# A four-block attention chain on one core: masked keys and values on VectorE, one product for the router's sum, an earlier first bias, and new instruction orders

### What is the reference?

```python
x = _L0_xattn_ref(x, ctx, ...)   # 16 heads of 8, causal scores, layer norm, relu FFN, layer norm
x = _L1_xattn_ref(x, ctx, ...)   # 16 heads of 8, no mask, gelu FFN, residuals
x = _L2_xattn_ref(x, ctx, ...)   # "router", below
x = _L3_xattn_ref(x, ctx, ...)   # RMS norm, 16 heads of 64, residual
```

```python
k = (key @ Wk + bk).reshape(b, s, 16, 8)          # L0 and L1: key product and its bias
v = (values @ Wv + bv).reshape(b, s, 16, 8)
...
text_proj = text_feat @ Wt.T + bt                 # L2
vision_proj = mean(vision_feat) @ Wv.T + bv       # one row for each sequence
agreement = jnp.sum(text_proj * vision_proj, axis=-1, keepdims=True)
routing_weights = softmax(2 * agreement)          # in the last iteration, over the tokens
gate = sigmoid(text_proj @ Wg_t + weighted_vision @ Wg_v + bg)
fused = text_feat + gate * weighted_vision
```

### What does the change do?

1. `km` moves from ACT to DVE: two `tensor_scalar` instructions that add `bk` and multiply by the mask; `bkm` and one small wait in the preamble go.
2. `vm` becomes two `tensor_tensor` products of full width with a mask tile `m_vc`; the clearing of `Vm` goes, four small DVE instructions that build `m_vc` are added to the preamble. The bank of `v.u` is laid out sequence pair first.
3. `ag` becomes one product of a tile of ones with `agree_in`, which a new DVE step `agree` makes: `x1T[1]` times `gv` spread over the tokens.
4. POOL does `xb` of group 0 ahead of the two weight subtractions.
5. All orders and bank assignments are new; TURN is 89.4057. PE's list now begins: xT, cT, q.0, k.0, vis, v.0, v.1, S.0.0, shift.0.0.2, shift.0.0.1, k3.2, ..., S.0.1, shift.0.1.2, k.1, **cT of group 1**, ...

```diff
-TURN = 88.4305
+TURN = 89.4057
...
                 elif kind == "v":
-                        last = split_mm(o[:, :].rearrange("p (l j f) -> p l j f", l=2, j=2)[:, :, i, :],
-                                        [part[:, pair] for part in context],
+                        last = split_mm(o[:, 2 * P * i:2 * P * (i + 1)], [part[:, pair] for part in context],
...
                 elif kind == "ag":
-                    pe.wait_ge(*ffn_ready(g, 1))
-                    pe.wait_ge(*gv_ready(g))
-                    for b in range(GB):
-                        rows = slice(b * L, b * L + L)
-                        last = mm(bank(g, "ag")[:, rows], gv[:, cg, 1, b:b + 1].broadcast_to([P, P]), x1T[1][:, rows],
-                                  start=(b == 0))
-                    last.then_inc(ag_filled.sem, 1)
+                    pe.wait_ge(*agree_in_ready(g))
+                    mm(bank(g, "ag")[:, :], ones[:, :], agree_in).then_inc(ag_filled.sem, 1)
...
-                elif kind == "km":
-                    for k in range(2):
-                        last = nc.scalar.activation(Km[l][:, :, k, :], bank(g, "k", l)[:, :].rearrange("p (b k) -> p b k", b=GB),
-                                                    ACT.Identity, bias=bkm[:, l, k:k + 1], scale=m_c2[:, k:k + 1])
...
-            pool.memset(Vm[:, :, :, :, :], 0.0).then_inc(vm_cleared, 1)
-            for name, high, low in (("wv3", high_v3, low_v3), ("wq3", high_q3, low_q3)):
+            def low_part(name, high, low):
...
                 if kind == "xb":
+                    if g == 0:
+                        low_part("wv3", high_v3, low_v3)
+                        low_part("wq3", high_q3, low_q3)
...
+            for r in range(2):
+                rows = slice(64 * r, 64 * r + 64)
+                own = cst[rows, CCOL["m_v"]:CCOL["m_v"] + P]
+                dve.tensor_copy(m_vc[rows, r, :], own)
+                dve.tensor_scalar(m_vc[rows, 1 - r, :], own, -1.0, 1.0, ALU.mult, ALU.add)
...
-            for l in range(2):
-                dve.tensor_scalar(bkm[:, l, :], m_c2[:, :], v(f"bk{l}"), None, ALU.mult)
...
+                elif kind == "km":
+                    dve.wait_ge(*k_filled(g, l))
+                    for k in range(2):
+                        last = nc.vector.tensor_scalar(Km[l][:, :, k, :], seqs(bank(g, "k", l)[:, :]), v(f"bk{l}"),
+                                                       m_c2[:, k:k + 1], ALU.add, ALU.mult)
+                    last.then_inc(km_ready.sem, 1)
                 elif kind == "vm":
-                        last = nc.vector.tensor_copy(own[:, :, :, k, :], both[:, :, :, k, :])
+                        last = nc.vector.tensor_tensor(Vm[:, :, 2 * u:2 * u + 2, k, :], both,
+                                                       m_vc[:, k, :].unsqueeze(1).unsqueeze(1).broadcast_to([P, 2, 2, P]),
+                                                       ALU.mult)
...
+                elif kind == "agree":
+                    dve.wait_ge(*ffn_ready(g, 1))
+                    dve.wait_ge(*gv_ready(g))
+                    nc.vector.tensor_tensor(seqs(agree_in), seqs(x1T[1][:, :]), over_tokens(gv[:, cg, 1, :]), ALU.mult)\
+                        .then_inc(agree_in_ready.sem, 1)
```

Of plan 2 (the steady groups), the new orders that the prediction speaks of, PE's and DVE's; steps of the next group fall between them, and their numbers follow from TURN:

```diff
@@ PLANS[2]["PE"]
+            h.1.0@92.0489 h.1.3@92.5807 h.1.1@93.2867 h.1.2@94.0323
+            f.1.0@98.0890 v3.2@100.8350 v3.6@102.4540 f.1.1@103.2340 f.1.2@104.2700 f.1.3@105.7420 k3.3@108.5620
+            ag@109.0290 k3.5@109.5120 gp@109.5690 v3.3@109.6600 k3.0@110.0360 v3.4@112.3100 v3.7@113.4330
+            k3.7@113.4930 v3.5@115.8690 k3.4@116.0540 v3.1@116.1130 k3.6@116.8320 lnT.2@118.3910 v3.0@118.9380
...
+            q3.7@137.4630 q3.5@137.8370 rows@138.8600 S3.0@140.1110 shift3.0.0@141.8310 shift3.0.1@143.6010
+            S3.1@144.9400 shift3.1.1@145.8290 PT3.0.1@146.6720 shift3.1.0@147.5760 PT3.0.0@147.9060 S3.2@148.7440
@@ PLANS[2]["DVE"]
+            sum.1.1.2@79.7504 ctx.1.1@91.5161 attout.1@91.8548 ffn.1@104.7390 agree@105.2070 amax@110.2840
+            gate_pre@113.5760 vis_route@115.3180 fuse@117.5860 stats.2@121.5840 z.2@121.9200 y_gamma@122.9810
...
+            km.1@52.2893 max.1.0.0@57.5953 max.1.0.3@58.0227 max.1.0.2@58.4640 max.1.0.1@61.0346 sum.1.0.3@61.9870
+            max3.0.1@141.6630 sum3.0.1@144.3230 max3.1.1@145.4910 sum3.0.0@145.9680 max3.1.0@146.1330
```

More of the change, by code:

```diff
@@ L54 @@
         "PE": """
[L55 to L74, removed]
@@ new lines @@
+        "DVE": """
+            xT@0.0830 c_low@5.7942 vis@7.2429 km.0@7.7559 max.0.0.2@10.4701 max.0.0.1@12.2139 max.0.0.0@17.5183
+            max.0.0.3@17.9223 sum.0.0.2@18.2376 sum.0.0.1@18.5873 sum.0.0.0@23.8796 sum.0.0.3@25.2451 vm.1@26.9244
+            vm.0@27.7141 max.0.1.2@28.2200 max.0.1.0@28.7110 max.0.1.3@29.6108 max.0.1.1@29.6665 sum.0.1.2@30.7272
+            sum.0.1.0@35.0450 sum.0.1.1@36.4969 sum.0.1.3@37.7857 ctx.0.0@38.5368 km.1@38.9244 ctx.0.1@42.6665
+            attout.0@45.1699 stats.0@47.7312 z.0@49.1375 ffn.0@50.4525 stats.1@51.3407 z.1@54.6162 gv@61.4227
+            max.1.0.3@65.3608 max.1.0.0@67.6190 max.1.0.1@68.5224 max.1.0.2@69.2027 sum.1.0.3@70.0014
+            sum.1.0.0@72.2020 sum.1.0.1@73.3369 sum.1.0.2@75.1011 max.1.1.1@81.2071 max.1.1.3@82.5729
+            max.1.1.0@83.7178 sum.1.1.1@83.8741 max.1.1.2@83.9913 sum.1.1.0@84.5737 sum.1.1.3@84.6310
+            sum.1.1.2@86.1615 ctx.1.0@88.4768 ctx.1.1@89.0130 attout.1@90.3650 ffn.1@101.5840 agree@103.0840
+            amax@105.6070 gate_pre@107.7790 vis_route@114.4510 fuse@115.9130 stats.2@117.7280 z.2@120.1610
+            y_gamma@120.1870 y_beta@123.7170 yn@125.7410 yn_low@128.0070 rms_own@133.4290 rms_rows@134.7070
+            max3.0.0@137.0440 max3.0.1@140.4200 max3.1.0@142.3560 max3.1.1@142.4520 sum3.0.0@142.7800
+            sum3.0.1@144.4930 sum3.1.0@147.4130 sum3.1.1@148.0980 max3.2.1@149.3270 max3.2.0@150.4440
+            max3.3.0@155.8160 sum3.2.0@156.3040 max3.3.1@158.5320 sum3.2.1@160.4570 sum3.3.0@168.1020
+            sum3.3.1@178.2410 out@184.4920""",
@@ new lines @@
+            v3.5@101.4080 f.1.2@104.3660 v3.4@104.7700 f.1.3@105.7660 k3.3@106.2240 ag@108.6950 gp@109.6310
+            v3.6@109.6650 v3.0@110.1980 v3.3@111.7710 k3.4@112.0950 v3.1@112.4480 k3.7@113.6140 v3.7@113.6580
+            k3.0@114.2360 k3.6@114.8060 k3.5@116.7340 lnT.2@117.4390 lnF.2@125.8570 q3.1@129.1540 q3.4@130.4640
+            q3.3@133.6240 q3.0@134.4450 q3.2@134.4790 q3.6@135.0380 q3.7@136.7020 q3.5@137.2520 rows@139.3360
+            S3.0@139.3570 shift3.0.0@141.3140 shift3.0.1@141.6650 S3.1@144.3630 shift3.1.1@145.8780 PT3.0.1@146.0130
@@ L644, in xattn_sequence_kernel @@
         gv_ready = Signal(sem("gv_ready"), "DVE", "gv")
-        km_ready = Signal(sem("km_ready"), "ACT", "km")
+        km_ready = Signal(sem("km_ready"), "DVE", "km")
         vm_ready = Signal(sem("vm_ready"), "DVE", "vm")
@@ L656, in xattn_sequence_kernel @@
         z_ready = Signal(sem("z_ready"), "DVE", "z")
+        agree_in_ready = Signal(sem("agree_in_ready"), "DVE", "agree")
         amax_ready = Signal(sem("amax_ready"), "DVE", "amax")
```

589 lines of the change are left out of this document (287 added, 302 removed).

### Where does the old version spend its time?

How to read it: one execution, slowest core, us unless ns; L and a number is a source line. 1 busy time by engine, 2 the same in 40 slices (tenths; PEclk the granted TensorE clock), 3 DMA queues, 4 the chain that set the end, 5 groups by cost and what they waited for, 6 DMA issues and landing times.

```text
span 1499.2 us, 49258 instructions
## 1 busy us (share of the span) xinstructions
PE 1415.1 (94%) x20583; PEld 1060.3 (71%) x20583; DVE 999.2 (67%) x2565; ACT 1004.2 (67%) x1943; POOL 497.1 (33%) x540
## 2 busy tenths in 40 slices
PE   4779999999999999999999999999999999999987
PEld 3546776768777677867767786776777767686766
DVE  3466867577785766777576676757667675766743
ACT  2446758676685767768586676768767676766645
POOL 2232513415252341524224151422425233152412
PEclk8999999999999999999999999999999999999999
DMA  4000000000000000000000000000000000000000
GB/s 143 2 15 1 17 8 3 23 2 24 1 17 9 3 23 2 24 2 17 9 2 24 2 24 2 17 9 2 24 1 17 23 2 10 1 10 1 3 8 9
DMA packets 27799, 20.04 MB, mean 13 GB/s; under 512 B 1088, under 2 KB 27200, under 8 KB 27328
## 3 DMA queue, kind: packets, MB, share of 16 engines
q1 hardware_dynamic: 27584, 16.90, 3.8%
HBM read 12.70 MB, written 4.19 MB: 11 GB/s over the span
## 4 chain that ended last, share of the span: by engine, by line
PE 83%; DVE 8%; ACT 4%; POOL 2%; issue 2%; DMA 1%; SPq 0%; DVEq 0%
PE bank L770 69%; PE bank L779 14%; DVE negmax L1338 2%; DVE sums L1485 2%; ACT prob L1166 1%; POOL prob L1237 1%; ACT room L1085 1%; DVE sums L1343 1%; POOL prob L1217 1%; DVE negmax L1479 0%; DVE rinv L1489 0%; ACT Q L1158 0%; ACT prob L1091 0%; ACT room L1070 0%; DMA vec<-in_vectors 0%
## 5 line engine op out<-in xcount | busy, mean ns | idle before, releaser
L1217 POOL TENSOR_TENSOR prob<-prob,rinv 128x512 f32<-128x512 f32 x256 | 261.5, 1043 | 326.1 <-DVE rinv L1345 326.1
L779 PE MATMUL bank<-cst,prob 128*128 128x128 f32 x1536 | 221.2, 279 | 18.4 <-POOL prob L1237 12.4
L779 PEld LDWEIGHTS bank<-cst,prob 128*128 128x128 f32 x1536 | 174.9, 142 | 57.4 <-issue 34.9
L1237 POOL TENSOR_TENSOR prob<-prob,rinv 128x512 f32<-128x512 f32 x128 | 131.6, 1043 | 232.1 <-DVE rinv L1489 232.1
L1098 ACT ACTIVATE probT<-bank 128x512 f32<-128x512 f32 x256 | 140.3, 605 | 96.2 <-PE bank L779 66.1
L1338 DVE TENSOR_REDUCE negmax<-bank 128x8 bf16<-128x512 f32 x256 | 162.1, 677 | 38.9 <-PE bank L770 37.2
L1343 DVE TENSOR_REDUCE sums<-prob 128x8 f32<-128x512 f32 x256 | 168.5, 658 | 21.4 <-ACT prob L1091 20.2
L1091 ACT ACTIVATE prob<-bank 128x512 f32<-128x512 f32 x256 | 145.2, 604 | 37.4 <-PE bank L770 36.5
L770 PE MATMUL bank<-negmax,ident_b 128*128 128x512 bf16 x384 | 137.7, 386 | 15.1 <-DVE negmax L1479 7.1
L770 PE MATMUL bank<-wt,Q 128*128 128x128 f32 x1024 | 126.4, 277 | 0.0
L770 PEld LDWEIGHTS bank<-wt,Q 128*128 128x128 f32 x1024 | 121.1, 192 | 3.1 <-issue 0.4
(11 more groups left out here) (167 smaller groups left out, 2963.1 us busy)
## 6 DMA issues: line engine op xcount, KB each, us to landing
x_in<-in_x SPq DMA_DIRECT2D x16, 256.0 KB, 2.8
c_in<-in_ctx SPq DMA_DIRECT2D x16, 256.0 KB, 3.2
out<-y SPq DMA_DIRECT2D x16, 256.0 KB, 2.5
Q<-in_split_weights SPq DMA_DIRECT2D x1, 1536.0 KB, 9.2
wt<-in_weights SPq DMA_DIRECT2D x1, 1024.0 KB, 10.9
wt<-in_weights SPq DMA_DIRECT2D x1, 640.0 KB, 6.1
wt<-in_weights SPq DMA_DIRECT2D x4, 128.0 KB, 10.7
cst<-in_constants SPq DMA_DIRECT2D x1, 229.0 KB, 2.7
```

What stands on the lines that cost most here:

```text
L779: last = nc.tensor.transpose(o[:, k * P:(k + 1) * P], src(k), ident)
L1217: nc.gpsimd.tensor_tensor(pr, pr, ri, ALU.mult).then_inc(norm_ready.sem, 1)
L1237: nc.gpsimd.tensor_tensor(pr, pr, ri, ALU.mult).then_inc(norm3_ready.sem, 1)
```

### How long did it take before?

| | us |
|---|---|
| median of three runs | 1499.79 |
| the profiled execution's own time | 1500.73 |
| its span, first to last instruction | 1499.2 |
| PE busy (share of span) | 1415.1 (94%) |
| PE weight loads | 1060.3 (71%) |
| DVE busy | 999.2 (67%) |
| ACT busy | 1004.2 (67%) |
| POOL busy | 497.1 (33%) |

### What was predicted before the run?

PE's own work was taken to bound steady turns (87.00 of 88.3 us busy), latency chains the start. -9 - 14.4 + 11.7 - 1 = -12.7 from 1500.73 gave 1488.0, set to 1487 for the median; range 1472 to 1506, own range 1481 to 1494.

### What happened to the run time?

New time over old: 0.9879, so faster.

The changed kernel takes 1481.41 us, median of three runs (1480.77 to 1485.32), against 1499.79 before: a ratio of 0.9879, 95% interval 0.9864 to 0.9895. 1487 was predicted, with 1472 to 1506 as the range; the forecast's own narrower range began at 1481. In a later round, with both kernels timed beside each other, it was 1480.41 against 1501.44. The profiled execution has a span of 1479.9 us, 19.3 less than before.

The account below looks back on a forecast made before the run.

Parts of the forecast that it names:

- Start, -9: Start of group 0: S.0.0 begins near 20.2 us, 11 us earlier; most of it kept, -9 us (bounds -11 and 0).
- Paid back by 135 us: Group 0: its chain waits elsewhere, so the start's 9 us are lost again before 135 us; 1496 us, chance 0.15.
- Router, -14.4: Router's sum on PE: one product for 8 saves 0.9 us in each of 16 groups, -14.4 (bounds -12.7 and -15.4).
- Masked keys, +11.7: DVE's queue behind S3.0: km.1 there adds 0.9 us of PE waits in each of 13 steady turns, +11.7 us.
- the signs named beforehand: If right: S.0.0 near 20 us, 32 ag records, turn near 88.2, PE near 86, negmax and norm waits near 2.
- Masked values and agree, 0: VectorE steps in the turn: full-width value products and agree both hidden, cost 0; uncovered 1.2 and 0.69 us a turn.
- End, -1: Last group, lnT.2's wait of 4.14 us: more PE steps ahead and a changed chain give -1 us (bounds -3 and +2).
- The queue hides it: Rival, steady turns: new orders leave only the waits of before, so the +11.7 goes; 1475 us, chance 0.27.
- VectorE becomes the bound: Rival, steady turns: km.1's full 1.55 us, agree and late probT add 2.65 us a turn; 1510 us, chance 0.20.
- The start gives nothing: Rival, group 0: S.0.0 begins early but its chain waits elsewhere and the 9 us are lost; 1496 us, chance 0.15.
- The SBUF port: At agree beside POOL's norm: two-input DVE reads and GpSimd reads exclude each other; agree could wait 1.04 us, up to 5 in all.

Follow-up runs that it names:

- the run of xb first: Kernel before, orders unchanged, with one edit: in group 0 GpSimd does xb ahead of the two low weight parts; 1493.01 us against 1501.21.
- variant with 8 products: Changed kernel with the router's sum put back to 8 products of 64 columns with own weights, without agree; 1490.5 us.
- the run with the two cheap edits: Kernel before, its orders and masks kept, with xb ahead of the low weight parts and the router's sum as agree and one product; 1482.36 us.

### Why was the prediction right in its sum, and where its steps were not?

The forecast's mechanism of the gain held: PE's work is the time, the early start and the shorter sum made the gain, and 18.4 of 1499.8 us came off where 12.7 were predicted. The sum came out near for a reason that is partly luck: two terms were wrong by 4 to 5 and by 10 us or more, in opposite directions. By PE's idle time: 40.9 us in the first 135 before, 34.0 after, -6.9 (predicted -9). In the last 216.2 us of before PE was busy 193.85, in the last 209.9 of after 191.01: idle 22.4 and 18.9, -3.5 (predicted -1). PE's idle time of the whole span went from 84.1 to 79.2, so the middle has +5.5 (predicted +11.7). With -14.4 of busy time that is -19.3.

- *Start, -9.* Of the right size (8.2 by the run of xb first), but the text gave the gain to xb first and to cT behind S.0.0 together, and each alone is enough. In the changed order xb first brings 1 to 2 by the medians, which is not clear of noise. What the idle time misses is the clock, which moved group 2's mark by 4 us between two executions of one kernel. "Paid back by 135 us" did not happen: the old orders keep 10.3 of 10.9 until group 12.
- *Router, -14.4.* PE's busy time fell by just that, which is partly chance: between executions with clocks of 0.993 and 0.994 the changed kernel and its variant with 8 products differ by 12.1 (1395.5 and 1407.6). By the time the sum is worth 9.1 or 10.1 (1490.5 - 1481.4 or - 1480.4; 8 to 11 by the ratios), and 9.5 in the orders of before: this term was too large by some 4 to 5 us. The 0.9 a group is about right in the undisturbed steady turn (0.8 in the old orders, 0.9 in the new); where the other 4 to 5 us stay is open, since the first two groups can hold 1.8 of them at most.
- *Masked keys, +11.7.* The step that failed: it measured next to nothing. It was worked out that VectorE's queue behind S3.0 comes late and PE waits on negmax and norm. No shift waits there: PE stands 0.77 at S.1.0 first, for a bank held by a late exp on ScalarE, and under that one wait the shifts and most of norm catch up. Behind S3.0 stand 0.77 + 0.26 = 1.03 where 1.45 and the 0.3 of PT3.1.1 were forecast, at O.1.0 0.23 for 0.4. Against this, lnF.0 comes 0.30 late, in a part of the turn that the forecast took as free of waits. The turn tells what the masks and the new orders cost together: with 8 products in both the shortest turn is 88.16 before and 88.22 in the new orders, with one product 87.32 and 87.36, so +0.05 where +0.9 was forecast. The idle time of the middle rose by 5.5, but that is not what the masks cost, since the turn did not grow. Of the signs named beforehand, the turn near 88.2 did not come (mean 87.68, not far from the 87.4 that was to show the term wrong), and the waits behind S3.0 were 1.0 on ScalarE and GpSimd, not 2 on negmax and norm; PE busy near 86, 32 records for the sum and S.0.0 near 20 us came.
- *Masked values and agree, 0.* Right: the half-width copies change nothing, and none of PE's waits in the turns looked at ends on agree. That the other layout and the new orders would bring nothing beside was not said; the run with the two cheap edits shows it.
- *End, -1.* Right in direction, 3.5 in size; the 4.14 wait became 3.54, the rest is spread over the last group.
- *Rivals.* "The queue hides it" (1475) had the mechanism of the keys right; its time missed by 6.4 as the forecast's did by 5.6, because the router's term was too large. "VectorE becomes the bound" did not come, but the old orders show how near it lies: the same edits at the wrong place of the queue cost 8 us a turn. "The start gives nothing" fell with the run of xb first.
- *The SBUF port.* The prediction had it at agree, for up to 0.4 x 13 us. In this trace agree falls beside norm in group 0 and takes 1.45 there, VectorE's row and GpSimd's:

```profile
111.59 1.45 DVE L1409 TENSOR_TENSOR room<-x1T,gv 128x512 f32<-128x512 f32 x1
```
```profile
108.44 4.05 POOL L1207 TENSOR_TENSOR prob<-prob,rinv 128x512 f32<-128x512 f32 x4 [11.04 <-DVE rinv L1343]
```

  It takes 1.45 once and 1.02 once; in the steady turns it takes 0.68, so the 5 us did not come. The place where the port cost PE time was the pair of fuse steps and rstd.0, which the new order put side by side.

### What carries over to other kernels?

When an in-order queue gets a new step, price what its wait holds up, not what the step takes: the same key step cost next to nothing in one place and made TensorE wait 3.3 us in another. Before adding up two edits, ask whether they remove the same wait, and try the cheap edits in the old order first: two of them gave the whole gain here. If a tiny step of GpSimd sits in a chain beside long VectorE steps on SBUF, try it on VectorE. And when you quote a wait from one turn, look at the same place in the others: the 0.51 of lnF.0 stood in one turn of ten, while 0.30 that no row named stood in the rest.
